# Step 0 of a two-layer graph network: the order of the exponential, the logits and the kept columns at tiles 2 and 6

## The diff under test

At tiles 2 and 6 of step 0 (`u` is the first of the two tiles that are transposed in a turn of the loop) ScalarE's exponential of tile `u + 8` is put before the copies of the kept columns of tile `u`, and TensorE's logits of tile `u + 9` before the transposition of tile `u`. At the other tiles, and in step 1, the order is the same as before.

```diff
+        def ahead_of_kept(u):
+
+            return u > 0 and u % G4 == 2 and u + 2 * G4 < NT
+
...
                     pu_copy(j)
                     if j < G4:
                         exps(G4 + j + 1)
+                if ahead_of_kept(u):
+                    exps(u + 2 * G4)
                 if u >= 0:
                     kept_columns(u, 0, 2)
                 if j < NT:
                     p_columns(j + 1)
                 if u >= 0:
                     kept_columns(u, 2, 4)
-                    if u + 2 * G4 < NT:
+                    if u + 2 * G4 < NT and not ahead_of_kept(u):
                         exps(u + 2 * G4)
...
                     p_u(j)
+                if ahead_of_kept(u):
+                    logits(u + 2 * G4 + 1)
                 if u >= 0:
                     transpose_kept(u, 0, 2)
...
                 if u >= 0:
-                    if u + 2 * G4 + 1 < NT:
+                    if u + 2 * G4 + 1 < NT and not ahead_of_kept(u):
                         logits(u + 2 * G4 + 1)
                     ax(u, NT // 2, NT)
```

## What the kernel has to compute

```python
def _adj_from_feats(Xa, W1, W2, W3):
    logits = (Xa @ W1) @ W2 @ (Xa @ W3).T
    idx = jnp.argsort(-logits, axis=1)
    vals = jnp.take_along_axis(logits, idx, axis=1)
    csum = jnp.cumsum(jax.nn.softmax(vals, axis=1), axis=1)
    k_i = jnp.sum(csum < 0.9, axis=1) + 1
    ...                                     # keep the k_i largest of each row
    return jax.nn.softmax(jnp.where(keep, logits, -jnp.inf), axis=1)
for s in range(2):
    A = _adj_from_feats(Xa, W1, W2, W3)     # 2048 x 2048
    Xf = Rf @ Xf                            # Rf, Rb: the adjacency, rows or columns normed
    Xb = Rb @ Xb
    Xa = A @ Xa
    Z = Z + (Xf @ U1[s] + Xb @ U2[s] + Xa @ U3[s])
```

## The kernel as it stood

| what | value |
|---|---|
| median of 3 runs | 1531.19 us (1530.53 to 1543.28) |
| the profiled execution, its own time | 1536.44 us |
| span of the profile | 1534.3 us |
| mean granted TensorE clock | 0.893 |
| VectorE busy | 1222.1 us (80%) |
| TensorE matmul busy | 1158.2 us (75%) |
| ScalarE busy | 560.6 us (37%) |
| chain that ended last | DVE 55%, PE 33%, issue 5%, ACT 4% |

### Profiler output for the unedited kernel

The page is one execution under the profiler, slowest core; times in us unless marked ns, Lnnn a source line. Parts: engine busy times, 40 slices in busy tenths (PEclk is TensorE's granted clock), DMA queues, the critical chain, the costliest instruction groups (busy, mean ns, idle before and its releaser), DMA issues.

```text
span 1534.3 us, 13659 instructions
## 1 busy us (share of the span) xinstructions
PE 1158.2 (75%) x4532; PEld 812.7 (53%) x4532; DVE 1222.1 (80%) x1946; ACT 560.6 (37%) x1244; POOL 241.3 (16%) x149
## 2 busy tenths in 40 slices
PE   3788898499683989991598669840980559999998
PEld 2455677377562745440355334520650447888887
DVE  2699877887796079998899989998999891777774
ACT  3454444245121256950466555640110133211110
POOL 0000010110110010221011002100110440544430
PEclk9988999799896999996699879975995789999999
DMA  5022210111100010220001000100020000122211
GB/s 165 1 96 103 76 64 30 58 59 50 59 11 4 11 58 1 89 82 34 1 35 69 35 1 35 69 35 0 28 83 0 26 1 0 59 93 92 86 71 38
DMA packets 22598, 73.22 MB, mean 48 GB/s; under 512 B 2896, under 2 KB 11024, under 8 KB 16368
## 3 DMA queue, kind: packets, MB, share of 16 engines
q1 hardware_dynamic: 16192, 60.86, 11.3%
q10 hardware_dynamic: 4608, 6.29, 1.1%
q0 software_dynamic: 1712, 5.12, 1.0%
HBM read 63.87 MB, written 8.39 MB: 47 GB/s over the span
## 4 chain that ended last, share of the span: by engine, by line
DVE 55%; PE 33%; issue 5%; ACT 4%; DVEq 1%; POOL 1%; DMA 1%; ACTq 0%; POOLq 0%
PE pM L1359 28%; DVE junk L862 16%; DVE low L904 5%; DVE top L906 5%; DVE low L960 3%; DVE nmax L840 3%; PE pL L1359 3%; PE pM L1469 2%; DVE low L944 2%; DVE em L969 1%; DVE em L933 1%; ACT ew L502 1%; DVE low L958 1%; DVE stats L801 1%; DVE junk L962 1%
## 5 line engine op out<-in xcount | busy, mean ns | idle before, releaser
L1469 PE MATMUL pM<-ident,em 128*128 128x128 f32 x448 | 67.4, 300 | 251.6 <-DVE dinv L1153 250.6
L1359 PE MATMUL pM<-g,adjb 128*128 128x512 f32 x512 | 222.9, 592 | 0.5 <-ACT g L592 0.5
L560 ACT ACTIVATE emt<-pM 128x512 f32<-128x512 f32 x128 | 70.6, 596 | 390.8 <-PE pM L1469 390.8
L862 DVE SCALAR_TENSOR_TENSOR junk<-ew,cur 128x2048 uint8<-128x2048 f32 x88 | 203.3, 2365 | 3.7 <-issue 2.9
L1469 PEld LDWEIGHTS pM<-ident,em 128*128 128x128 f32 x448 | 58.5, 155 | 267.7 <-DVE dinv L1153 258.4
L1359 PEld LDWEIGHTS pM<-g,adjb 128*128 128x128 f32 x512 | 97.2, 190 | 117.6 <-issue 115.8
L1359 PE MATMUL pM<-r,emt 128*128 128x256 f32 x512 | 129.8, 410 | 8.2 <-ACT emt L560 8.2
L1359 PE MATMUL pM<-xc,adjb 128*128 128x257 f32 x512 | 123.3, 396 | 7.4 <-ACT ew L502 5.1
L1359 PE MATMUL pM<-xc,emt 128*128 128x256 f32 x512 | 124.6, 398 | 3.4 <-ACT emt L560 2.4
L1359 PEld LDWEIGHTS pM<-r,emt 128*128 128x128 f32 x512 | 104.0, 207 | 31.6 <-issue 9.8
L1359 PEld LDWEIGHTS pM<-xc,adjb 128*128 128x128 f32 x512 | 100.9, 200 | 27.6 <-issue 6.3
(11 more groups left out here) (299 smaller groups left out, 2009.6 us busy)
## 6 DMA issues: line engine op xcount, KB each, us to landing
adjb<-in_adjt SPq DMA_DIRECT2D x48, 1024.0 KB, 4.9
pu_spill<-pub ACTq DMA_DIRECT2D x16, 256.0 KB, 2.2
pub<-pu_spill SPq DMA_DIRECT2D x16, 256.0 KB, 5.1
r<-in_x SPq DMA_DIRECT2D x1, 2048.0 KB, 8.4
z_spill<-aux POOLq DMA_DIRECT2D x16, 128.0 KB, 2.1
xc<-z_spill POOLq DMA_DIRECT2D x1, 2048.0 KB, 9.5
g<-in_x SPq DMA_DIRECT2D x1, 2048.0 KB, 11.2
out_x<-ew ACTq DMA_DIRECT2D x16, 128.0 KB, 1.7
```

The source lines that it names most:

```text
L560: act.activation(emt[:, 4 * c:4 * c + 4, :], pT[1 - c % 2][:, :], ACT.Copy).then_inc(s_et, 1)
L862: passes.append(mark(dve.scalar_tensor_tensor(like_ew(junk[:, t % 2, :], t), ew_of(t), cur[:, col(t), 0:1], ew_of(t), ALU.is_ge, ALU.mult, ...
L1359: return pe.matmul(out, lhs, rhs, start=(k == 0), stop=(k == n - 1))
L1469: ins = pe.transpose(pT[1 - c % 2][:, m * P:(m + 1) * P], columns(em_of(T), T, i), ident[:, :])
```

## Measured

Run time stayed within half a per cent, down by 0.43%.

Over 20 runs each, the median went from 1535.77 us to 1528.9 us. The ratio is 0.9957, with a 95% interval of 0.9947 to 0.9967: by this ratio the change makes the kernel 6.6 us faster, with a range of 5 to 8 us (the medians themselves lie 6.9 us apart). Of the three runs that the prediction started from, two lay at the low end of what the 20 show and one (1543.28 us) was the highest of all; their median, 1531.19 us, is thus low. The span of the profiled execution went from 1534.3 to 1530.1 us.

The account below looks back on a forecast made before the run. It took step 0 to be bound by turns, VectorE searching while TensorE idles, then VectorE waiting for logits. 1531.2 us less 11.8 for the waits and 1 for transposes gave 1518.4, predicted as 1518 us, range 1511 to 1524.

Parts of the forecast that it names:

- 11.8 us: Step 0, tiles 2 and 6: the part of VectorE's two waits forecast to go from the path, about 6 us at each.
- What bounds the kernel there: Step 0: bound by turns, VectorE searching while TensorE idles, then VectorE waiting for logits, 9.35 us at tile 2, 9.69 at tile 6.
- When the exponential can start: ScalarE at tile 2: put ahead, the exponential starts about where the first kept-column copy did, 228.48 instead of 234.36, 5.9 us earlier.
- Logits and row maximum with it: Tile 2, behind the exponential: the logits and the next row maximum also come 5.9 us earlier.
- At tile 6 likewise: Tile 6 of step 0: about 6 us of VectorE's wait go there as at tile 2.
- Shorter idle may spare about 1 us: TensorE after its 13.47 us idle time: shorter idle may spare about 1 us of the slow transposes, 1.97 us for eight.
- The moved work should cost nothing: Tiles 2 and 6: transposition and attention product, later by some 5 us, 2 us net, fall into TensorE's idle time.
- The strongest way to the other side: Later kept columns hold back VectorE's next masks, the waits come back there, and 2 us twice make it 1536 us.

## Looking back

### Why the prediction was wrong

It forecast 1518 us (1511 to 1524), and 1528.9 us was measured. The kernel became faster because VectorE's two waits for logits in step 0 shrank by 8.7 us together; it fell short of the forecast because TensorE's clock fell to half in waits on that path, so that 3.1 of the 11.8 us forecast there did not come.

- **What bounds the kernel there: right.** VectorE's wait for one tile's logits at tile 2 and at tile 6 of step 0 was 9.35 and 9.69 us, and shortening it moved all that came after. With the change the waits were 5.06 and 5.31 us.
- **When the exponential can start: right.** Put ahead of the copies of the kept columns, it started 1.06 us after ScalarE's copy `pub`, which drains the product ahead, began; that is where the first kept copy had stood, at tile 2 and at tile 6 alike.
- **"Logits and row maximum with it", 5.9 us at each place: wrong, and this is the step that failed.** The prediction carried the old duration of the logits, 1.9 us, to their new place. There TensorE has no work to do while the exponential runs: its wait rose from 0.97 to 3.21 us, its granted clock fell from 1.0 to 0.5 (2.4 to 1.2 GHz) in that wait, and the logits took 3.59 us. That is 1.7 us lost at tile 2. The trace of before held a warning: five of seven sets of logits in step 1 behind a TensorE wait of 2.69 us took 2.45 to 3.47 us instead of 1.9.
- **"At tile 6 likewise": wrong by about as much (4.4 us, not 5.9), in another way.** There the moved logits ran at full clock behind the same 3.21 us wait. The logits of tile 14, between the two places and not moved at all, ran at half clock too (3.41 us instead of 1.90). TensorE's list up to tile 6 was late by that 1.5 us, so that its last product ahead of the wait began 2.91 us earlier than before and not 4.42, and with it came late the copy `pub` and the exponential behind it. Of the 11.8 us, 8.7 arrived: 4.3 and 4.4.
- **The main cause, shown:** when TensorE was kept busy in its waits ahead of the logits at tiles 2, 4 and 6 with products that nobody reads, all three sets of logits ran at full clock, VectorE's waits fell to 3.27 and 3.81 us (6.1 and 5.9 us of gain), and the median was 1525.69 us beside 1528.99 for the change alone; a second pair gave 1525.54 beside 1528.36. The 95% intervals of the ratios overlap within each pair, so the waits and the clock show the cause, and the medians give its size only roughly. Filling only some of the waits brought nothing that could be measured: with those at tiles 2 and 6 filled, the logits of tile 14, which stand at tile 4, still fell (median 1529.47 us), and with the wait at tile 4 filled alone, the logits at tile 6 ran at half clock instead (1528.54 us).
- **"Shorter idle may spare about 1 us": wrong.** The idle time ahead of the transposes of tile 8 fell from 13.47 to 6.58 us, and they took 1.97 us as before; no run shows that shorter idle spares any of it. From tile 6 to the first row maximum of step 1 VectorE's lead shrank from 8.8 to 7.8 us instead; one pass of its search that took 2.83 us instead of 2.35 accounts for about half of that, a wait for TensorE ahead of a mask (6.45 us instead of 6.18) for a quarter, and nothing was run on the rest.
- **The moved work should cost nothing: right.** It stayed inside TensorE's idle time, which after it was still 11.68 us ahead of tile 4 and 6.58 us ahead of tile 8. The forecast size of the delay, 5 us at first and 2 us net, came at tile 6 (5.1 and 1.6 us); at tile 2, with products at half clock, it was 6.8 and 4.1 us.
- **The strongest way to the other side, VectorE's masks held back: did not happen.** The two mask waits that TensorE ends were 4.41 and 6.45 us after, 4.21 and 6.18 before, and 4.49 and 6.10 in a second trace of the changed kernel. The time named for this case is also a slip: 2 us twice on 1531.2 make 1535.2, not 1536.
- **The base.** 4.6 us of the miss of 10.9 us are not the change's: the three runs that it was reckoned from had a median of 1531.19 us, the 20 runs of before 1535.77 us.

In the profiled span 7.8 us of gain at the start of step 1 became 4.2 us at the end. One set of logits in step 1 that took 1.90 us before took 3.25 us, which cost VectorE 1.4 us; later, the products behind a TensorE wait of 3.01 us ran partly at half clock (granted clock 0.75 over that stretch, 1.00 before), which cost TensorE another 1.7 us of its lead. In a second trace of the changed kernel the gain of the span was 7.1 us. The trace taken first is thus no measure of the end; the 20 runs are.

The two levels match what the Trainium skill says of back-to-back products in "TensorE: Matmul & The Clock Gate", section "Wait — 56ns, not 53.3ns?": 426.7 ns from start to start for 512 columns at the low clock, 215.7 ns at the high one. The traces here agree: 0.43 us and 0.22 us.

### What to carry to other kernels

When a product is moved to where its operand is ready sooner, ask what TensorE does while it waits for that operand: the old place had other work in front of it, and the duration from the trace holds only with that work there. Price the move with the product at half clock as well as at full clock, and look whether useful work can stand in the new wait. Look in the trace at hand for products that already run slow behind waits of that length. Filling one wait of several may only hand the fall to another (with the wait ahead of tile 14 filled alone, the fall came at tile 15; with all three filled, at tile 12, where VectorE did not wait for it), so judge a remedy by all waits of the path together.

### What the runs showed of the hardware that was not expected

The length of the wait alone did not decide whether the clock fell. In the kernel before, the logits of tile 14 stood behind a wait of 2.42 us at full clock; in three traces of the change the clock was at half there, behind the same 2.42 us. Behind 3.21 us the logits of tile 15 ran at full clock in the same three traces, and at half clock when the wait ahead of tile 14 had been filled. The Trainium skill says in "TensorE: Matmul & The Clock Gate", section "What's actually happening", of the slow products at the start of a kernel that their number is "run-variable". The traces here show the like in the midst of a kernel: the logits of tile 10, which no kernel here changed, took 1.90 us in one trace of the change and 3.04 us in another. What sets which wait is hit stays open.
